# Combine weights turned one iteration earlier and loaded in pairs, and pair 14's low part moved to VectorE

## The chip, the cores and the metric

The kernel runs on the 8 cores of one Trainium2 chip. Each core takes two of the 16 batches and does the whole computation for them with all weights; the cores exchange nothing. The time is device microseconds of the slowest core. It is the median of several runs: 74.31 us before the change (three runs, 73.94 to 74.40).

## What is computed

The reference is a gated cross-attention followed by a mixture of eight experts, both as residual branches on x (16 x 128 tokens, width 128). The change touches the second branch only. Cut to it:

```python
probs = jax.nn.softmax(x @ Wg + bg, axis=-1)
top_v, top_i = jax.lax.top_k(probs, 2)
top_v = top_v / (top_v.sum(axis=-1, keepdims=True) + 1e-06)
combine = jnp.einsum('bsk,bske->bse', top_v, jax.nn.one_hot(top_i, 8))
for e in range(8):
    h = jax.nn.silu(x @ W1[e] + b1[e]) * (x @ W3[e] + b3[e])       # width 512
    out = out + combine[..., e:e+1] * (h @ W2[e] + b2[e])
x = x + tanh(g_ffn) * out
```

Every expert is computed for every token, and the combine weights (two per token are not zero) are applied afterwards.

## The kernel before, in words

**Layout.** Activations are held turned: 128 features on the partitions, T = 256 tokens (two batches of 128) along the free axis. An expert's 512 hidden features are four blocks of 128. Two blocks make a *pair*; there are PAIRS = 16 pairs, t = 0 to 15, and expert e owns pairs 2e and 2e + 1.

**Precision.** For experts 1 to 7 a product is made of three matmuls in fp32r (`three`, L691 to L695): high x high, low x high, high x low. So each weight and each hidden activation is split into a high part, made by a cast on ScalarE (`w_hi`, `hh`), and a low part, the difference (`w_lo`, `hl`). The low part of weights is made on GpSimd. The low part of the hidden activations, `hl`, is made on GpSimd for even t, and on VectorE for odd t (`on_vector`, `low`). Expert 0 and the last pair, t = 15, use plain fp32 and need no parts.

**One pair** goes through these steps: `up_gate(t)` on TensorE (12 matmuls into two PSUM banks), `silu(t)` on ScalarE (two activations, bank to `hf`), `hidden(t)` on VectorE (two instructions, (gate + b3) x silu), `high(t)` on ScalarE, `low(t)` on VectorE or the L307 subtraction on GpSimd, and `down(t)` on TensorE (6 matmuls, or 2 in plain fp32). down adds an expert's two pairs into the bank `y_ps[e]`: bank 6 for even e, bank 7 for odd e, columns 0 to 255.

**The order** is the order in which each engine's code is written. All engines but SyncE run a loop over t = 0 to 15. TensorE runs ahead by LAG = 3: up_gate(t + 3), then down(t). ScalarE: silu(t), high(t - 1), a weight cast. VectorE: hidden(t), low(t - 1), and at t = 6, 7, 9, 11, 13, 15 the weighing of the experts 0 to 5 (`weigh`: y_ps[e] x weight row, then `add`). The weighing of expert e frees its bank: down of pair 2e waits for the weighing of expert e - 2 (`y_read`, L902). After the loop VectorE weighs expert 6 and, in halves, expert 7 (`weigh_last`, L644 to L656), and the output goes out.

**The combine weights.** The router runs on VectorE as 13 steps (L597 to L615) spread between the `hidden` calls; the last one writes `cw`, tokens on the partitions. TensorE turns it into PSUM (`cT_ps`, L924), ScalarE copies it to SBUF (`cT`, L432), SyncE writes cT to HBM (`c_rows`, L249) and reads each of the eight rows back, broadcast to 128 partitions, into `cbc` (L254). `weigh(e)` waits for row e (`c_in[e]`). cT also enters a small product with the biases b2.

**Rings of buffers.** up(3) and up(4) write the bank that silu(t - 3) reads, and from t = 5 on up(t) writes the one that silu(t - 2) reads; `hf` has four slots.

Of the kernel before, what the change touches and what calls it, by code (L numbers as in the profile page):

```python
# [8 lines left out]
NB = BATCHES // CORES  # L9
P = 128  # L10
D = 128
T = NB * P
# [5 lines left out]
EXPERTS = 8  # L18
# [11 lines left out]
EP = FB // 2  # L30
# [55 lines left out]
def build(nc, in_a, in_b, in_g, in_w, c_rows, out):  # L86
# [3 lines left out]
    with ExitStack() as stack:  # L90
# [50 lines left out]
        e12, cw = sb("e12", [P, NB, 2, EXPERTS]), sb("cw", [P, NB, EXPERTS])  # L141
# [21 lines left out]
        cT_ps, acc_ps = bank[6][0:EXPERTS, T:2 * T], bank[3][:, 0:T]  # L163
# [45 lines left out]
        ROUTED = 13  # L209
# [15 lines left out]
        def on_vector(t):  # L225
            return EP <= t < PAIRS - 1 and t % 2 == 1
# [9 lines left out]
        def _(sp):  # L236
# [14 lines left out]
            for e in range(EXPERTS):  # L251
                if e:
                    sp.wait_ge(c_in[e - 1], 16)
                sp.dma_start(cbc[:, e, :], c_rows[e:e + 1, :].to_broadcast([P, T])).then_inc(c_in[e], 16)  # L254
# [58 lines left out]
        def _(act):  # L313
# [112 lines left out]
            for t in range(PAIRS):  # L426
                silu(t)
                if t > EP:
                    high(t - 1)
                if t == 4:  # L430
                    act.wait_ge(cT_full, 1)
                    nc.scalar.copy(cT[:, :], cT_ps).then_inc(cT_done, 1)  # L432
                for _ in range(EARLY_CASTS if t < EP else 1):
                    if late:
                        split_hi(*late.pop(0))

        @block.vector
        def _(dve):
# [152 lines left out]

            def after_exp():
                dve.wait_ge(ex_done, 1)
                return ve.tensor_reduce(s4[:, :], ex, AX.X, ALU.add)

            pairs = [P, NB, 2, EXPERTS]
# [14 lines left out]
                lambda: ve.tensor_tensor(e12[:, :, :, :], iota.unsqueeze(1).unsqueeze(1).to_broadcast(pairs),  # L611
                                         topf.unsqueeze(3).to_broadcast(pairs), ALU.is_equal),
                lambda: ve.tensor_tensor(cw1, e12[:, :, 0, :], wide(topv[:, :, 0], EXPERTS), ALU.mult),
                lambda: ve.tensor_tensor(cw2[:, :, :], e12[:, :, 1, :], wide(topv[:, :, 1], EXPERTS), ALU.mult),
# [62 lines left out]
            for t in range(PAIRS):  # L677
                hidden(t)
                if on_vector(t - 1):
                    low(t - 1)  # L680
# [9 lines left out]
        def _(pe):  # L690
# [228 lines left out]
            for t in range(PAIRS):  # L919
                if t == 2:  # L920
# [5 lines left out]
                if t + LAG < PAIRS:  # L926
                    up_gate(t + LAG)
                down(t)
                if t == 2:
                    pe.wait_ge(cT_done, 1)  # L930
# [64 lines left out]
```

## Time and profile before

| what | us |
|---|---|
| median of three runs | 74.31 |
| the profiled execution | 73.97 |
| its span on the slowest core (core 3) | 72.4 |
| spans of the eight cores | 69.7, 67.9, 70.2, 72.4, 69.1, 70.7, 69.0, 70.3 |
| busy on core 3: TensorE matmuls, VectorE, ScalarE, GpSimd | 61.5, 42.2, 45.2, 40.2 |

The profiled execution takes 1.57 us more than core 3's span; that part lies around the first and the last instruction. Each core's trace has its own time zero, at the start of its span. A busy time says little by itself: an engine that is idle may be waiting, and only the wait that ends last at some point moves the end. The rows further down are therefore read for what released each step.

### The profile page before, as it was taken

What the parts mean: (1) busy time and instruction counts of PE and PEld (TensorE: products, weight loads), DVE (VectorE), ACT (ScalarE), POOL (GpSimd) and SP (SyncE); (2) the same over time, 40 slices, a digit from 0 to 9 for tenths busy, and PEclk for the clock granted to TensorE, in tenths of its full rate; (3) what the DMA queues carried; (4) which work ended last, traced back from release to release, by engine and by line L of the source; (5) the groups of instructions that cost most, each with busy time, mean ns of one, the idle gap of its engine ahead of it and who ended that gap; (6) DMA issues with size and microseconds to landing.
All of it is one profiled execution on the core that took longest, in us unless ns stands there. A gap on an engine that the chain in (4) does not pass through costs nothing.

```text
span 72.4 us, 1987 instructions; the slowest of 8 cores (67.9 to 72.4 us)
## 1 busy us (share of the span) xinstructions
PE 61.5 (85%) x551; PEld 52.7 (73%) x551; DVE 42.2 (58%) x129; ACT 45.2 (62%) x107; POOL 40.2 (56%) x46
## 2 busy tenths in 40 slices
PE   0799999999999889999999990599899999994600
PEld 0689954346798659999987990599799999993400
DVE  3914587863455534787747480803979778868040
ACT  1564868875570584899999988058498755670000
POOL 4800063600670389949879999992099994215000
PEclk9999999999999999999999999999999999999999
DMA  0734987887889776867910013061304022130302
GB/s 0 191 102 95 285 171 214 160 271 157 258 156 288 215 187 148 294 195 213 196 46 9 1 36 41 4 58 11 72 9 77 11 62 44 28 69 13 68 9 72
DMA packets 5499, 8.21 MB, mean 113 GB/s; under 512 B 744, under 2 KB 2288, under 8 KB 5488
## 3 DMA queue, kind: packets, MB, share of 16 engines
q1 hardware_dynamic: 5344, 8.07, 45.5%
q8 instruction: 5, 0.08, 0.5%
q14 instruction: 6, 0.05, 0.3%
q10 hardware_dynamic: 144, 0.00, 0.1%
HBM read 7.93 MB, written 0.14 MB: 112 GB/s over the span
## 4 chain that ended last, share of the span: by engine, by line
PE 45%; DMA 41%; DVE 4%; issue 4%; ACT 2%; SPq 0%; DVEq 0%; ACTq 0%
DMA wide<-c_rows 39%; PE bank L698 37%; PE bank L694 2%; PE bank L693 2%; PE bank L695 2%; DMA c_rows<-cT 2%; DVE rden L540 1%; ACT hh L422 1%; PE bank L743 1%; DVE filler L451 1%; DVE early L656 1%; PE bank L786 1%; ACT wide L411 1%; DVE x L557 0%; DVE oT L543 0%
## 5 line engine op out<-in xcount | busy, mean ns | idle before, releaser
L268 POOL TENSOR_TENSOR w_lo<-w_raw,w_hi 128x512 fp32r<-128x512 f32 (+1 forms) x21 | 25.9, 1259 | 6.2 <-DVE w_hi L547 4.4
L411 ACT ACTIVATE wide<-bank,b_sb 128x256 f32<-128x256 f32 x32 | 13.5, 479 | 6.7 <-PE bank L695 6.7
L693 PE MATMUL bank<-x2h,w_hi 128*128 128x256 f32 x56 | 16.2, 289 | 0.2 <-DVE hl L641 0.2
L694 PE MATMUL bank<-x2h,w_lo 128*128 128x256 f32 x56 | 15.6, 279 | 0.0
L695 PE MATMUL bank<-x2l,w_hi 128*128 128x256 f32 x56 | 15.6, 279 | 0.0
L307 POOL TENSOR_TENSOR hl<-wide,hh 128x512 fp32r<-128x512 f32 (+1 forms) x8 | 9.2, 1151 | 8.0 <-ACT hh L422 7.9
L326 ACT CAST w_hi<-w_raw 128x512 fp32r<-128x512 f32 (+1 forms) x19 | 11.5, 615 | 0.0
L693 PEld LDWEIGHTS bank<-x2h,w_hi 128*128 128x128 f32 x56 | 10.5, 188 | 0.8 <-issue 0.7
L631 DVE SCALAR_TENSOR_TENSOR wide<-bank,b_sb,wide 128x256 f32<-128x256 f32 x20 | 8.7, 478 | 3.6 <-PE bank L695 2.3
L694 PEld LDWEIGHTS bank<-x2h,w_lo 128*128 128x128 f32 x56 | 10.5, 188 | 0.0
L695 PEld LDWEIGHTS bank<-x2l,w_hi 128*128 128x128 f32 x56 | 10.5, 187 | 0.0
L693 PE MATMUL bank<-hh,w_hi 128*128 128x256 f32 x26 | 7.5, 289 | 3.4 <-DVE early L664 2.4
L693 PEld LDWEIGHTS bank<-hh,w_hi 128*128 128x128 f32 x26 | 4.9, 188 | 3.9 <-issue 3.9
L694 PE MATMUL bank<-hh,w_lo 128*128 128x256 f32 x26 | 7.3, 281 | 0.0
L695 PE MATMUL bank<-hl,w_hi 128*128 128x256 f32 x26 | 7.3, 281 | 0.0
L698 PE MATMUL bank<-filler 128*128 128x256 f32 (+1 forms) x12 | 5.2, 588 | 2.2 <-DVE bias_k L456 2.2
L631 DVE SCALAR_TENSOR_TENSOR bank<-bank,b_sb,wide 128x256 f32<-128x256 f32 x12 | 5.3, 487 | 1.3 <-ACT wide L411 0.7
L664 DVE TENSOR_TENSOR early<-bank,wide 128x256 f32<-128x256 f32 x7 | 3.0, 421 | 5.2 <-DMA wide<-c_rows 5.2
L364 ACT ACTIVATE wide<-bank 77x512 f32<-77x512 f32 x8 | 4.3, 591 | 2.4 <-PE bank L698 2.4
L698 PEld LDWEIGHTS bank<-filler 128*128 128x128 f32 x12 | 2.9, 259 | 3.5 <-issue 3.1
L422 ACT CAST hh<-wide 128x512 fp32r<-128x512 f32 (+1 forms) x8 | 4.4, 576 | 0.9 <-DVE wide L631 0.9
L695 PEld LDWEIGHTS bank<-hl,w_hi 128*128 128x128 f32 x26 | 4.9, 189 | 0.0
(148 smaller groups left out, 113.6 us busy)
## 6 DMA issues: line engine op xcount, KB each, us to landing
w_raw<-in_w SPq DMA_DIRECT2D x24, 256.0 KB, 3.8
wide<-c_rows SPq DMA_DIRECT2D x8, 128.0 KB, 3.2
a_sb<-in_a SPq DMA_DIRECT2D x1, 270.0 KB, 2.8
a_sb<-in_a SPq DMA_DIRECT2D x1, 128.0 KB, 2.9
out_T<-early SPq DMA_DIRECT2D x1, 128.0 KB, 1.7
b_sb<-in_b SPq DMA_DIRECT2D x1, 116.0 KB, 4.0
wp_sb<-in_b SPq DMA_DIRECT2D x4, 16.0 KB
gates<-in_g ACTq DMA_DIRECT2D x1, 1.0 KB, 3.0
```

The source lines that it names most:

```text
L268: nc.gpsimd.tensor_tensor(w_lo[:, slot(e), s], w_raw[:, e, s], w_hi[:, slot(e), s].bitcast(f32), ALU.subtract).then_inc(lo_done[e], 1)
L307: nc.gpsimd.tensor_tensor(hl[:, t % HB, s], hf[:, t % FFB, s], hh[:, t % HB, s].bitcast(f32), ALU.subtract).then_inc(hl_done, units)
L326: nc.scalar.copy(w_hi[:, slot(e), s], w_raw[:, e, s]).then_inc(hi_done[e], 1)
L364: nc.scalar.activation(probs[:, b, r, :], score[b][r][0:KEYS, :], ACT.Exp).then_inc(probs_done, 1)
L411: nc.scalar.activation(hf[:, t % FFB, k * T:(k + 1) * T], up[t][:, k * T:(k + 1) * T], ACT.Silu, bias=b1[:, 2 * t + k:2 * t + k + 1]).then ...
L422: nc.scalar.copy(hh[:, t % HB, s], gate[t][:, s] if on_vector(t) else hf[:, t % FFB, s]).then_inc(hh_done, units)
L631: ve.scalar_tensor_tensor(out=gate[t][:, s] if on_vector(t) else hf[:, t % FFB, s], in0=gate[t][:, s], scalar=b3[:, 2 * t + k:2 * t + k + ...
L664: ve.tensor_tensor(yt[:, e % 2, :], y_ps[e], cbc[:, e, :], ALU.mult).then_inc(y_read, 1)
L693: nc.tensor.matmul(dst, a_hi, b_hi, start=start, stop=False)
L694: nc.tensor.matmul(dst, a_lo, b_hi, start=False, stop=False)
L695: return nc.tensor.matmul(dst, a_hi, b_lo, start=False, stop=stop)
L698: return nc.tensor.matmul(dst, a, b, start=start, stop=stop, **more)
```

## The change

It has four parts.

1. *Router.* The steps 10 to 12 (a comparison and two products) become one step of a memset and four scalar_tensor_tensor instructions, one for each batch and pick. The router has 11 steps, and its last one now runs ahead of hidden(2).
2. *Turning and copying.* TensorE turns cw at t = 1, between up_gate(4) and down(1), and not at t = 2 ahead of up_gate(5). The result goes to bank 7 and not to bank 6, and TensorE waits for the copy ahead of down(2), which is the first to write bank 7. ScalarE copies it at t = 2, after the cast that follows silu(2), and not at t = 4 after high(3).
3. *Loading.* Broadcast e waits for the landing of row e - 2 and not of row e - 1, so that two are in flight.
4. *Pair 14.* Its low part is made on VectorE (`on_vector(14)` is true). hidden(14) leaves its result in the gate bank; high(14) and low(14) stand ahead of silu(15) and hidden(15), and GpSimd has no part in it.

```diff
-        ROUTED = 13
+        ROUTED = 11
...
         def on_vector(t):
-            return EP <= t < PAIRS - 1 and t % 2 == 1
+            return EP <= t < PAIRS - 1 and (t % 2 == 1 or t == PAIRS - 2)
...
-        cT_ps, acc_ps = bank[6][0:EXPERTS, T:2 * T], bank[3][:, 0:T]
+        cT_ps, acc_ps = bank[7][0:EXPERTS, T:2 * T], bank[3][:, 0:T]
...
             for e in range(EXPERTS):
-                if e:
-                    sp.wait_ge(c_in[e - 1], 16)
+                if e >= 2:
+                    sp.wait_ge(c_in[e - 2], 16)
                 sp.dma_start(cbc[:, e, :], c_rows[e:e + 1, :].to_broadcast([P, T])).then_inc(c_in[e], 16)
...
             for t in range(PAIRS):
+                if t == PAIRS - 1:
+                    high(t - 1)
                 silu(t)
-                if t > EP:
+                if EP < t < PAIRS - 1:
                     high(t - 1)
-                if t == 4:
-                    act.wait_ge(cT_full, 1)
-                    nc.scalar.copy(cT[:, :], cT_ps).then_inc(cT_done, 1)
                 for _ in range(EARLY_CASTS if t < EP else 1):
                     if late:
                         split_hi(*late.pop(0))
+                if t == 2:
+                    act.wait_ge(cT_full, 1)
+                    nc.scalar.copy(cT[:, :], cT_ps).then_inc(cT_done, 1)
...
+            def each_pick(op):
+                hold()
+                for b in range(NB):
+                    for k in range(2):
+                        ins = op(b, k)
+                return ins
...
-                lambda: ve.tensor_tensor(e12[:, :, :, :], iota.unsqueeze(1).unsqueeze(1).to_broadcast(pairs),
-                                         topf.unsqueeze(3).to_broadcast(pairs), ALU.is_equal),
-                lambda: ve.tensor_tensor(cw1, e12[:, :, 0, :], wide(topv[:, :, 0], EXPERTS), ALU.mult),
-                lambda: ve.tensor_tensor(cw2[:, :, :], e12[:, :, 1, :], wide(topv[:, :, 1], EXPERTS), ALU.mult),
+                lambda: each_pick(lambda b, k: ve.scalar_tensor_tensor(
+                    out=(cw1, cw2)[k][:, b, :], in0=iota, scalar=topf[:, b, k:k + 1],
+                    in1=topv[:, b, k:k + 1].to_broadcast([P, EXPERTS]), op0=ALU.is_equal, op1=ALU.mult)),
...
             for t in range(PAIRS):
+                if t == PAIRS - 1:
+                    low(t - 1)
                 hidden(t)
-                if on_vector(t - 1):
+                if on_vector(t - 1) and t < PAIRS - 1:
                     low(t - 1)
...
             for t in range(PAIRS):
-                if t == 2:
+                if t + LAG < PAIRS:
+                    up_gate(t + LAG)
+                if t == 1:
                     pe.wait_ge(route_step, ROUTED)
                     pe.wait_ge(silu_done, 6)
                     for b in range(NB):
                         ins = nc.tensor.transpose(cT_ps[:, cols(b)], cw[:, b, :], ident)
                     ins.then_inc(cT_full, 1)
-                if t + LAG < PAIRS:
-                    up_gate(t + LAG)
+                if t == 2:
+                    pe.wait_ge(cT_done, 1)
                 down(t)
                 if t == 2:
-                    pe.wait_ge(cT_done, 1)
                     mm(acc_ps, b2, cT[:, :], start=False, skip_group_check=True).then_inc(base_full, 1)
```

TensorE, around t = 1 and t = 2. The first row is the end of up_gate(4); down(1) is the pair of matmuls from `wide` (hf) into bank 6; then come the two transposes of cw, up_gate(5) into banks 0 and 2, down(2) into bank 7 and the bias product from cT. Before:

```order
L695 MATMUL bank5<-x2l,w_hi 128x256
L698 MATMUL bank6<-wide,w_raw 128x256 [waits h_done] x2
L924 MATMUL bank6<-ident_sb,cw 8x128 [waits route_step,silu_done]
L924 MATMUL bank6<-ident_sb,cw 8x128
L693 MATMUL bank0<-x2h,w_hi 128x256 [waits silu_done]
...
L693 MATMUL bank7<-hh,w_hi 128x256 [waits hi1_done,lo_done1,hl_done]
...
L698 MATMUL bank3<-cT,b_sb 128x256 [waits cT_done]
```

The same place in the changed kernel:

```order
L704 MATMUL bank5<-x2l,w_hi 128x256
L935 MATMUL bank7<-ident_sb,cw 8x128 [waits route_step,silu_done]
L935 MATMUL bank7<-ident_sb,cw 8x128
L707 MATMUL bank6<-wide,w_raw 128x256 [waits h_done] x2
L702 MATMUL bank0<-x2h,w_hi 128x256 [waits silu_done]
...
L702 MATMUL bank7<-hh,w_hi 128x256 [waits cT_done,hi1_done,lo_done1,hl_done]
...
L707 MATMUL bank3<-cT,b_sb 128x256
```

The transposes have moved ahead of down(1), and the wait for the copy from the bias product to down(2).

ScalarE, as a difference, at two places: after silu(2) (bank 7), the cast of a weight and silu(3) (bank 0), high(2), silu(4) (bank 1), high(3); and at the end of the loop silu(14) (bank 1), high(13) from bank 5, high(14), silu(15) (bank 0).

```order
 L411 ACTIVATE wide<-bank7,b_sb 128x256 x2
 L326 CAST w_hi<-w_raw 128x512
+L437 COPY cT<-bank7 8x256
 L411 ACTIVATE wide<-bank0,b_sb 128x256 x2
...
 L422 CAST hh<-bank4 128x512
-L432 COPY cT<-bank6 8x256
 L326 CAST w_hi<-w_raw 128x512
...
 L422 CAST hh<-bank5 128x512
+L422 CAST hh<-bank2 128x512
 L411 ACTIVATE wide<-bank0,b_sb 128x256 x2
-L422 CAST hh<-wide 128x512
```

The copy of cT has moved up past silu(3), high(2), a cast, silu(4) and high(3); high(14) reads its bank and stands ahead of silu(15).

VectorE at the end of the loop. hidden(14) is the pair that reads bank 2, low(13) the `hl` from bank 5, hidden(15) the pair that reads bank 4, and then comes the weighing of expert 5 from bank 7. Before:

```order
L631 SCALAR_TENSOR_TENSOR wide<-bank2,b_sb,wide 128x256 [waits gate_full,silu_done]
L631 SCALAR_TENSOR_TENSOR wide<-bank2,b_sb,wide 128x256 [waits silu_done]
L641 TENSOR_TENSOR hl<-bank5,hh 128x512 [waits hh_done,down_done]
L631 SCALAR_TENSOR_TENSOR wide<-bank4,b_sb,wide 128x256 [waits gate_full,silu_done]
L631 SCALAR_TENSOR_TENSOR wide<-bank4,b_sb,wide 128x256 [waits silu_done]
L664 TENSOR_TENSOR early<-bank7,wide 128x256 [waits down_done,c_in5,acc_done]
```

The same place in the changed kernel:

```order
L638 SCALAR_TENSOR_TENSOR bank2<-bank2,b_sb,wide 128x256 [waits gate_full,silu_done]
L638 SCALAR_TENSOR_TENSOR bank2<-bank2,b_sb,wide 128x256 [waits silu_done]
L648 TENSOR_TENSOR hl<-bank5,hh 128x512 [waits hh_done,down_done]
L648 TENSOR_TENSOR hl<-bank2,hh 128x512 [waits hh_done,down_done]
L638 SCALAR_TENSOR_TENSOR wide<-bank4,b_sb,wide 128x256 [waits gate_full,silu_done]
L638 SCALAR_TENSOR_TENSOR wide<-bank4,b_sb,wide 128x256 [waits silu_done]
L671 TENSOR_TENSOR early<-bank7,wide 128x256 [waits down_done,c_in5,acc_done]
```

One more subtraction, low(14), stands ahead of hidden(15) and of the weighing of expert 5.

## Rows read from the trace of the kernel before

**Rows 1.** The page, part 4: shares of the chain that ended last, by engine.

```profile
PE 45%; DMA 41%; DVE 4%; issue 4%; ACT 2%; SPq 0%; DVEq 0%; ACTq 0%
```

**Rows 2.** Spans and mean granted TensorE clock of two cores (all eight were listed).

```profile
core 1: 67.9 us, clock 0.992
...
core 3: 72.4 us, clock 1.000
```

**Rows 3.** The chain of core 3: start us, us, what.

```profile
38.81 1.39 DMA c_rows<-cT
...
40.26 5.00 DMA wide<-c_rows
...
45.32 4.40 DMA wide<-c_rows
...
66.25 3.04 DMA wide<-c_rows
```

**Rows 4.** Timeline of core 3, VectorE: start, us, engine line op out<-in [idle <-releaser].

```profile
35.51 0.16 DVE L615 TENSOR_TENSOR cw<-bank,cw 128x16 f32<-128x16 f32 x1
...
41.65 0.88 DVE L631 SCALAR_TENSOR_TENSOR wide<-bank,b_sb,wide 128x256 f32<-128x256 f32 x2 [1.03 <-PE bank L695]
42.44 0.68 DVE L641 TENSOR_TENSOR hl<-bank,hh 128x512 fp32r<-128x512 f32 x1
45.36 0.42 DVE L664 TENSOR_TENSOR early<-bank,wide 128x256 f32<-128x256 f32 x1 [2.23 <-DMA wide<-c_rows]
...
62.01 0.88 DVE L631 SCALAR_TENSOR_TENSOR wide<-bank,b_sb,wide 128x256 f32<-128x256 f32 x2 [0.32 <-PE bank L695]
...
64.13 0.88 DVE L631 SCALAR_TENSOR_TENSOR wide<-bank,b_sb,wide 128x256 f32<-128x256 f32 x2 [0.65 <-PE bank L695]
64.92 0.41 DVE L664 TENSOR_TENSOR early<-bank,wide 128x256 f32<-128x256 f32 x1
...
69.39 0.49 DVE L651 TENSOR_TENSOR early<-bank,wide 128x128 f32<-128x128 f32 x2 [2.43 <-DMA wide<-c_rows]
```

**Rows 5.** Timeline of core 1, VectorE: weighings of expert 0 and of the last.

```profile
42.59 0.42 DVE L664 TENSOR_TENSOR early<-bank,wide 128x256 f32<-128x256 f32 x1
...
64.92 0.49 DVE L651 TENSOR_TENSOR early<-bank,wide 128x128 f32<-128x128 f32 x2 [1.49 <-PE bank L698]
```

**Rows 6.** Timeline of core 3, TensorE.

```profile
35.87 1.03 PE L698 MATMUL bank<-wide,w_raw 128*128 128x256 f32 x4
36.74 0.38 PE L924 MATMUL bank<-ident_sb,cw 128*8 128x128 f32 x2
...
46.03 0.36 PE L693 MATMUL bank<-hh,w_hi 128*128 128x256 f32 x1 [2.45 <-DVE early L664]
...
66.31 0.36 PE L693 MATMUL bank<-hh,w_hi 128*128 128x256 f32 x1 [0.93 <-POOL hl L307]
```

**Rows 7.** Timeline of core 3, ScalarE.

```profile
34.84 0.65 ACT L326 CAST w_hi<-w_raw 128x512 fp32r<-128x512 f32 x1
35.35 0.88 ACT L411 ACTIVATE wide<-bank,b_sb 128x256 f32<-128x256 f32 x2
...
38.39 0.36 ACT L432 COPY cT<-bank 8x256 f32<-8x256 f32 x1
...
40.93 0.83 ACT L411 ACTIVATE wide<-bank,b_sb 128x256 f32<-128x256 f32 x2
...
62.01 0.59 ACT L422 CAST hh<-bank 128x512 fp32r<-128x512 f32 x1
63.40 0.84 ACT L411 ACTIVATE wide<-bank,b_sb 128x256 f32<-128x256 f32 x2 [0.81 <-PE bank L695]
```

**Rows 8.** Timeline of core 3, GpSimd.

```profile
36.66 1.43 POOL L307 TENSOR_TENSOR hl<-wide,hh 128x256 fp32r<-128x256 f32 x2 [0.78 <-ACT hh L422]
38.05 3.79 POOL L268 TENSOR_TENSOR w_lo<-w_raw,w_hi 128x512 fp32r<-128x512 f32 x3
41.80 1.31 POOL L307 TENSOR_TENSOR hl<-wide,hh 128x512 fp32r<-128x512 f32 x1
```

More of the change, by code:

```diff
@@ L140, in build @@
         top, topi = sb("top", [P, NB, 8]), sb("topi", [P, NB, 8], u32)
-        e12, cw = sb("e12", [P, NB, 2, EXPERTS]), sb("cw", [P, NB, EXPERTS])
+        cw = sb("cw", [P, NB, EXPERTS])
         cT = sb("cT", [EXPERTS, T])
@@ L594, in after_exp @@
                 return ve.tensor_reduce(s4[:, :], ex, AX.X, ALU.add)
-            pairs = [P, NB, 2, EXPERTS]
             router = [
```

## Prediction

> **What bounds the kernel now.** I read the spans of the cores first. Core 3 is the slowest with 72.4 us and core 1 the fastest with 67.9 us [rows 2], so I ask what core 3 waits for and core 1 does not. The page's chain puts 41% of core 3's span on DMA, beside 45% on TensorE [rows 1]. The chain in order of time shows which transfer: the copy of cT ends, cT goes to HBM in 1.39 us, and then the eight broadcasts of its rows follow one another, each issued when the one before has landed, the first at 40.26 and the last at 66.25, landing at 69.29 [rows 3]. The first two take 5.00 and 4.40 us. The final weighing begins at 69.39, right after the last row [rows 4].
>
> The row chain hurts core 3 in two places. First, row 0 lands at 45.26. The weighing of expert 0 starts at 45.36 [rows 4], and TensorE, whose product down(4) reuses that expert's bank, idles 2.45 us and resumes at 46.03, 0.67 us after the weighing started [rows 6]. Second, later rows are late too. From the weighing of expert 0 to the final weighing core 3 takes 69.39 - 45.36 = 24.03 us [rows 4], while core 1, whose final weighing is released by TensorE, takes 64.92 - 42.59 = 22.33 us [rows 5]. So 22.33 us is what TensorE's own work needs from there, tail stall included, and 24.03 - 22.33 = 1.70 us on core 3 is waiting for rows 1 to 7.
>
> At the tail there is a third wait: down(14) starts at 66.31 on TensorE after an idle 0.93 us, released by GpSimd's low part hl [rows 6].
>
> All sums are made against the profiled execution: 73.97 us, of which 72.4 is core 3's span and 1.57 lies around it. The median of the three runs is 74.31, 0.34 above it.
>
> **Fused selection on VectorE.** Three instructions before the last sum become a memset and four tiny ones; no step is left between hidden(2) and hidden(3). Even the old last step, at 35.51, was over before TensorE's new need at 35.87 [rows 4, 6], so I cost it at nothing. The cover is large: the consumer of hidden(2), high(2), moves later on ScalarE anyway (next part). Without that cover it would cost at most the extra two tiny instructions, about 0.16 us each by the old last step [rows 4].
>
> **Transposes an iteration sooner.** They now stand where down(1) began, at 35.87, and take 0.38 us, so cT is in PSUM at about 36.25 [rows 6]. ScalarE reaches its copy after the cast of 34.84, which ends at 35.5 [rows 7]; it waits about 0.8 us. The copy takes 0.36 us [rows 7] and ends near 36.7 instead of 38.75: **2.05 us sooner**. The write to HBM ends near 38.15 (36.75 + 1.39), and rows 0 and 1 are issued at about 38.2. With the flight of 5.00 us that core 3 saw, row 0 lands at 43.2.
>
> **What is queued behind the new wait.** On ScalarE stands silu(3), which began at 35.35 [rows 7] and now begins at 36.6, 1.25 us later. The old copy's place gives back about 0.3, so silu(6) moves from 40.93 to 41.9. Who waits for that: TensorE's up_gate(5) reuses the bank of silu(3), and waits some 0.4 to 0.7 us; hidden(6) on VectorE comes now 41.65 - 40.93 = 0.72 us behind silu(6), where TensorE and not silu released it; I take 0.6, so 42.5; low(5) follows 0.79 behind it (42.44 - 41.65), at 43.3, and with its 0.68 us the weighing of expert 0 can begin at **44.0** [rows 4, 7]. GpSimd is the other way: hl(4) began at 41.80 at the end of an unbroken queue that starts with high(2), so it shifts by 1.25 to 43.05 and ends at 44.36 [rows 8]. Both fit down(4) at about 44.67 (44.0 + 0.67), where it was 46.03. The path has moved from the row to the engines' queues: **1.36 us** gained on core 3.
>
> **Two rows at a time.** No row of this trace has two broadcasts in flight, so I bound it: nothing extra (row 0 lands at 43.2, hidden behind 44.0) and fully shared, where both land after 5.00 + 4.40 = 9.4 us, at 47.6 [rows 3]. I take a value near the first, up to a microsecond more, since core 1 shows no congestion at that time: its row 0 was there for a weighing at 42.59 [rows 5]. In pairs all rows are in by about 38.2 + 9.4 + 3 x 3.04 = 57 even at the shared price for the first two, far ahead of a final weighing near 66. So the **1.70 us** of later waits goes.
>
> One page speaks against this part. The Trainium skill, "DMA: Bandwidth & Descriptors", section "Latency and other measured facts", says that a DMA's completion cost grows with the load on HBM and shrinks when it is light. Core 3's trace agrees in tendency: 5.00 and 4.40 us for the first two rows, 3.04 for the last [rows 3]. By that rule rows issued 2 us sooner and in pairs fly longer, which is the first rival below.
>
> **Low part of pair 14 on VectorE.** hidden(14) ends at 62.89; high(14) now stands ahead of silu(15), takes about 0.59 us like high(13) and ends near 63.6; silu(15), at 63.40 before, hardly moves [rows 4, 7]. low(14) takes 0.68 us, to about 64.3, so hidden(15) starts at 64.3 instead of 64.13 and the weighing of expert 5 at 65.1 instead of 64.92 [rows 4]. That weighing is what is late next: down(14) writes the bank that it reads. 65.1 + 0.67 = 65.77 against 66.31 [rows 6]: **0.54 us** gained, not the whole GpSimd stall. All times here are in the old frame.
>
> **Sum for core 3.** Weighing of expert 0 at 44.0, plus 22.33 - 0.54 = 21.79, gives a final weighing at 65.8. From there to the end of the span stays 72.4 - 69.39 = 3.0 us: 68.8. With 1.57 around it: 70.4, that is 73.97 - (1.36 + 1.70 + 0.54) = 70.37. Relative to the median 74.31 the same gain gives 70.7. The 0.34 is spread of landing times that should partly go too, so I predict **70.5 us**.
>
> **Rivals.**
> A. *The pair shares the path.* Row 0 lands later than 43.9. Every microsecond beyond costs one. Halfway between my bounds, at 45.5, the time is 71.9 to 72.2. Fully shared, at 47.6: weighing at 47.7, plus 21.79, 3.0 and 1.57 gives 74.1, no change. For it: 5.00 and 4.40 us on core 3 [rows 3]. Against: core 1 [rows 5].
> B. *The earlier wait on ScalarE goes deeper.* If TensorE reaches the transposes late, or hl(6), queued behind hl(4) on GpSimd, no longer keeps ahead of down(6), the 1.25 us is paid a second time: 71.6 to 72. For it: GpSimd has no gap after 36.66 until hl(4) [rows 8]. Against: TensorE must itself do two iterations between those products.
> C. *The delay on ScalarE is hidden*, and the weighing of expert 0 starts as soon as row 0 is in, at 43.3 and not at 44.0: 69.8, or 69.4 with the whole idle 0.93 us of the tail gone [rows 6].
> D. *Slower.* The same place as A, but row 0's flight grows beyond what both flights add up to now. The gain is used up when the weighing of expert 0 starts at 69.39 - 21.79 = 47.6, that is a flight of 9.3 us from 38.2 in the fast frame; over 1% (0.75 us) slower from a flight of some 10.1 us on, and a flight of 11 us gives 75.7. For it: nothing above 5.00 us is seen for a row. Against: a pair that merely shares ends at 9.4.
> E. *It doesn't do what it says*: core 3's excess is its slow transfers and not their being one after another. Then the serial wait would only shorten by the 2.05 us earlier start: 71.9. This needs the pairs to bring nothing, and is A's half-way price with another cause; I count it there.
>
> **Chances.** Forecast (69.8 to 71.3) 0.62; A and E 0.20, of which 0.05 near 74; B 0.08; C 0.06; D 0.04. The range of 8 in 10 reaches from 69.5 to 72.2. A measurement of this kernel can tell about 1% from no change. Faster by over 1% holds for the forecast, B, C and three quarters of A: 0.91. Within 1%: 0.05. Slower: 0.04.
>
> **What the profile of the changed kernel would show.** The copy of cT on ScalarE near 36.7, behind a wait of 0.8 us released by the transposes; silu(3) 1.2 us later; a short wait on TensorE ahead of up_gate(5). Rows 0 and 1 issued within half a microsecond near 38.2, landing at 43 to 44, and the last row before 57. down(4) at about 44.7, released by VectorE or GpSimd. No wait for a row after that and a chain that holds no broadcasts at the end. low(14) on VectorE, and down(14) released by the weighing of expert 5. All cores within about 1 us of each other. The prediction is wrong if row 0 lands after 45, if the chain still runs through the broadcasts at its end, or if TensorE waits for GpSimd in down(6).

## The result and the profile after

| | before | changed |
|---|---|---|
| median of 4 runs, us | 74.36 (73.94 to 80.68) | 70.78 (70.57 to 71.84) |
| median of the counted runs, us (how many) | 74.31 (3) | 70.70 (3) |
| ratio of the counted runs | | 0.9528, 95% interval 0.9469 to 0.9587 |
| profiled execution, us | 73.97 | 70.70 |
| span of its slowest core, us | 72.4 (core 3) | 69.1 (core 7) |

The forecast was 70.5 us, between 69.5 and 72.2, and faster by over 1% with a chance of 0.91. The kernel became 4.7% faster, at 70.78 us. Some executions of every kernel take some per cent longer, mostly with a lower granted TensorE clock on some cores, so the ratios, and the medians called "counted", leave them out (on the chip of the first four experiments two to four of the cores 0 to 3 were near 0.90 in every execution: the total times there say little, and the steps are read from cores 4 to 7).

The gain was smaller on other chips. On one where the changed kernel ran again later, the counted medians were 72.90 us before (3 runs) and 70.92 changed (2 runs), ratio 0.9726 (0.9556 to 0.9897). On another, the changed kernel with the old selection steps, which cost nothing (below), had 70.52 us (2 runs) for 71.83 before (3 runs). So the changed kernel takes much the same time on all three, and it is the kernel before that was slower on the chip of the forecast.

Spans of some cores after, which answer to [rows 2]:

```profile
core 0: 69.0 us, clock 1.000
core 1: 68.0 us, clock 0.991
...
core 3: 68.7 us, clock 0.998
...
core 7: 69.1 us, clock 1.000
```

Core 3 went from 72.4 to 68.7 us. The eight cores ended within 1.1 us of each other, where it was 4.5.

The page after, part 4: shares of the chain that ended last, by engine and then by line. It answers to [rows 1].

```profile
DMA 53%; PE 29%; SPq 8%; DVE 3%; issue 3%; DVEq 0%
DMA w_raw<-in_w 45%; PE bank L702 10%; PE bank L704 9%; PE bank L703 9%; DMA wide<-c_rows 5%; SPq L241 4%; DMA c_rows<-cT 4%; SPq L247 2%; PE bank L707 1%; DVE early L671 1%; DVE wide L638 1%; SPq L239 1%; DVE early L663 1%; SPq L238 1%; SPq L237 1%
```

A reader who stops at "DMA 53%" would think that nothing was won, as it was 41%. The second line shows what that DMA is now: 45% are weight loads ahead of the write of cT, and the broadcasts of rows have 5%, one row. The chain of core 7 around that row (start us, us, what) shows how the two are joined; it answers to [rows 3]:

```profile
31.67 5.74 DMA w_raw<-in_w
...
37.47 0.33 SPq L247
...
37.89 2.54 DMA c_rows<-cT
...
40.49 3.62 DMA wide<-c_rows
...
44.20 0.44 DVE early L671
...
44.87 0.36 PE bank L702
```

On this core SyncE was still in its weight loads: the last one has to wait for an earlier load, which took 5.74 us, and only then comes the write of cT. The write left at 37.89 and took 2.54 us, and row 0 landed at 44.11. There is one row in this chain, and TensorE after it, which idled 1.04 us ahead of down(4) on this core.

Core 3 is the one that the sum was made for. Its ScalarE, around the copy of cT (start us, us, engine line op out<-in, idle before it and its releaser), answers to [rows 7]:

```profile
34.49 0.65 ACT L326 CAST w_hi<-w_raw 128x512 fp32r<-128x512 f32 x1
36.00 0.36 ACT L437 COPY cT<-bank 8x256 f32<-8x256 f32 x1 [0.86 <-PE bank L935]
36.27 0.82 ACT L411 ACTIVATE wide<-bank,b_sb 128x256 f32<-128x256 f32 x2
...
41.58 0.82 ACT L411 ACTIVATE wide<-bank,b_sb 128x256 f32<-128x256 f32 x2
```

The copy now stands behind a wait of 0.86 us for the transposes, and silu(3) behind the copy; silu(6) is the last row. Core 3's VectorE, which answers to [rows 4]:

```profile
34.14 0.17 DVE L622 TENSOR_TENSOR cw<-bank,cw 128x16 f32<-128x16 f32 x1
...
42.15 0.88 DVE L638 SCALAR_TENSOR_TENSOR wide<-bank,b_sb,wide 128x256 f32<-128x256 f32 x2 [0.87 <-ACT wide L411]
42.97 0.69 DVE L648 TENSOR_TENSOR hl<-bank,hh 128x512 fp32r<-128x512 f32 x1
43.57 0.41 DVE L671 TENSOR_TENSOR early<-bank,wide 128x256 f32<-128x256 f32 x1
...
61.32 0.69 DVE L648 TENSOR_TENSOR hl<-bank,hh 128x512 fp32r<-128x512 f32 x1 [0.26 <-ACT hh L422]
61.93 0.87 DVE L638 SCALAR_TENSOR_TENSOR wide<-bank,b_sb,wide 128x256 f32<-128x256 f32 x2
62.71 0.41 DVE L671 TENSOR_TENSOR early<-bank,wide 128x256 f32<-128x256 f32 x1
...
65.44 0.49 DVE L658 TENSOR_TENSOR early<-bank,wide 128x128 f32<-128x128 f32 x2 [0.79 <-PE bank L707]
```

The weighing of expert 0, at 43.57, has no wait in brackets any more: it follows hidden(6) and low(5) in its own queue, and the wait ahead of those is for silu(6) on ScalarE. The final weighing, at 65.44, is released by TensorE and not by a row. Core 3's TensorE, which answers to [rows 6]:

```profile
35.53 0.38 PE L935 MATMUL bank<-ident_sb,cw 128*8 128x128 f32 x2
35.75 1.03 PE L707 MATMUL bank<-wide,w_raw 128*128 128x256 f32 x4
37.23 0.36 PE L702 MATMUL bank<-x2h,w_hi 128*128 128x256 f32 x1 [0.46 <-ACT wide L411]
...
44.24 0.35 PE L702 MATMUL bank<-hh,w_hi 128*128 128x256 f32 x1 [0.17 <-issue]
...
63.38 0.36 PE L702 MATMUL bank<-hh,w_hi 128*128 128x256 f32 x1 [0.39 <-DVE early L671]
```

The idle 2.45 us ahead of down(4) is down to 0.17 (44.24), the one ahead of down(14) from 0.93 to 0.39, and a new one of 0.46 stands ahead of up_gate(5).

Two distances describe a core from here on, as both are free of how early the core got going: from the transposes to the weighing of expert 0 (8.04 us on core 3: 43.57 - 35.53), and from there to the final weighing (21.87: 65.44 - 43.57). After the change the first is 8.04 to 8.06 us on seven cores, and 8.92 on core 7 with its late row. The second is 21.83 to 21.91 on all eight.

### The profile page after: what moved, and what is told of

Same layout as the page of the kernel before. It is cut to its first block, busy times and chain, and to the rows that moved or that the text cites. A ratio compares the mean times of both kernels' runs of the same rounds, so it can differ in the third digit from the quotient of the medians.

```text
span 69.1 us, 1986 instructions; the slowest of 8 cores (68.0 to 69.1 us)
## 1 busy us (share of the span) xinstructions
PE 60.7 (88%) x551; PEld 51.9 (75%) x551; DVE 43.0 (62%) x132; ACT 45.1 (65%) x107; POOL 39.0 (56%) x45
## 4 chain that ended last, share of the span: by engine, by line
DMA 53%; PE 29%; SPq 8%; DVE 3%; issue 3%; DVEq 0%
DMA w_raw<-in_w 45%; PE bank L702 10%; PE bank L704 9%; PE bank L703 9%; DMA wide<-c_rows 5%; SPq L241 4%; DMA c_rows<-cT 4%; SPq L247 2%; PE bank L707 1%; DVE early L671 1%; DVE wide L638 1%; SPq L239 1%; DVE early L663 1%; SPq L238 1%; SPq L237 1%
## 5 line engine op out<-in xcount | busy, mean ns | idle before, releaser
L307 POOL TENSOR_TENSOR hl<-wide,hh 128x512 fp32r<-128x512 f32 (+1 forms) x7 | 7.9, 1141 | 3.8 <-ACT hh L422 3.8
L638 DVE SCALAR_TENSOR_TENSOR wide<-bank,b_sb,wide 128x256 f32<-128x256 f32 x18 | 7.9, 479 | 3.1 <-ACT wide L411 1.8
L638 DVE SCALAR_TENSOR_TENSOR bank<-bank,b_sb,wide 128x256 f32<-128x256 f32 x14 | 6.2, 487 | 4.1 <-PE bank L704 2.3
L648 DVE TENSOR_TENSOR hl<-bank,hh 128x512 fp32r<-128x512 f32 x7 | 4.8, 685 | 0.3 <-ACT hh L422 0.3
L703 PEld LDWEIGHTS bank<-hh,w_lo 128*128 128x128 f32 x26 | 4.9, 188 | 0.0
```

The lines of the kernel that those rows point to most:

```text
L307: nc.gpsimd.tensor_tensor(hl[:, t % HB, s], hf[:, t % FFB, s], hh[:, t % HB, s].bitcast(f32), ALU.subtract).then_inc(hl_done, units)
L638: ve.scalar_tensor_tensor(out=gate[t][:, s] if on_vector(t) else hf[:, t % FFB, s], in0=gate[t][:, s], scalar=b3[:, 2 * t + k:2 * t + k + ...
L648: ve.tensor_tensor(hl[:, t % HB, :], gate[t][:, :], hh[:, t % HB, :].bitcast(f32), ALU.subtract).then_inc(low_done, 1)
L703: nc.tensor.matmul(dst, a_lo, b_hi, start=False, stop=False)
```

## The experiments

Ratios are against runs of the kernel before on the same chip. "Base" says which kernel an edit is made in. The first four experiments share one chip, the next three (from the separate selection to the last weight loads) a second, and the rest a third.

**Pairs alone.** Base: the kernel before.

```diff
             for e in range(EXPERTS):
-                if e:
-                    sp.wait_ge(c_in[e - 1], 16)
+                if e >= 2:
+                    sp.wait_ge(c_in[e - 2], 16)
```

> The kernel before with nothing changed but the pairs: broadcast e waits for row e - 2. My account: row 0 still lands about 45 on the slowest core, so down(4) stays near 46 and only the waits for rows 1 to 7 (1.70 us on core 3) go; the time is 74.36 - 1.7 = 72.7 us and no chain ends on a broadcast. If two broadcasts in flight share the path, row 0 lands up to 4.4 us later and the time is 74 to 76. If the early start does all of the work and pairs none, 74.4.

Measured: median 74.37 us (before there: 74.2), so the 72.7 us of the account did not come. On cores 4 to 7 the weighing of expert 0 still waited for row 0, 1.20 to 2.13 us, and began at 44.16 to 45.40. From there to the final weighing it took 22.32, 22.22, 23.78 and 22.23 us. Core 4's VectorE:

```profile
45.37 0.42 DVE L664 TENSOR_TENSOR early<-bank,wide 128x256 f32<-128x256 f32 x1 [2.11 <-DMA wide<-c_rows]
...
67.69 0.49 DVE L651 TENSOR_TENSOR early<-bank,wide 128x128 f32<-128x128 f32 x2 [1.49 <-PE bank L698]
```

So the pairs take away the waits for later rows (no final weighing waits for one), and can't touch the wait for row 0. Core 6's 23.78 has another cause. Its TensorE idled about 2 us ahead of down(4):

```profile
45.87 0.52 PE L693 MATMUL bank<-hh,w_hi 128*128 128x256 f32 x1 [2.01 <-DVE early L664]
```

and the table by stretches of the same core (from:to and length in us; busy share of PE, PEld, DVE, ACT, POOL; granted clock; DMA share; GB/s) shows what it came back to:

```profile
44.00:45.00 1.00, 0.00 (x0) 0.00 (x0) 0.00 (x0) 1.00 (x3) 1.00 (x2) 1.00 0.51 179
45.00:46.00 1.00, 0.13 (x1) 0.17 (x2) 0.64 (x2) 0.17 (x1) 1.00 (x2) 0.95 0.00 1
46.00:47.00 1.00, 1.00 (x5) 1.00 (x6) 1.00 (x4) 0.00 (x0) 1.00 (x1) 0.50 0.21 59
...
48.00:49.00 1.00, 1.00 (x7) 1.00 (x7) 0.00 (x0) 0.11 (x1) 1.00 (x2) 0.50 0.16 39
49.00:50.00 1.00, 1.00 (x9) 1.00 (x9) 0.05 (x1) 1.00 (x3) 0.53 (x1) 0.84 0.29 76
```

The granted clock is 0.50, that is 1.2 GHz, from the restart to somewhere in the slice from 49, with TensorE busy throughout, and the core is 1.5 us behind its neighbours (23.78 - 22.3). Cores 4 and 5 idled longer, 2.32 and 2.34 us, and kept 1.00, as core 3 of before did with its 2.45. So a wait of this length sometimes has a second price. The change takes away this wait on most cores, but not all stretches at the low clock: in the later run of the changed kernel core 7 had a granted clock of 0.72 between 20 and 22 us, long before the transposes.

**The changed kernel with serial rows.** Base: changed, the edit above turned round.

> The changed kernel with its rows loaded one after another again. My account: on a core with transfers as slow as core 3 had before, row 7 lands at 69.29 - 2.05 = 67.2, past the final weighing at 66, and the time is about 71.9 us, 1.1 over the changed kernel. Rival: an early start alone is enough (eight flights of 3.1 us after 40.5 end at 65.6 even on the core whose rows start last), and the time is that of the changed kernel, 70.8.

Measured: median 73.36 us; cores 4 to 7: 8.04 to 8.06 us to the weighing of expert 0, and 21.86 to 21.89 from there. Both are those of the changed kernel with pairs, and no final weighing waits for a row. On these four cores the pairs bring nothing. Core 0, with a granted clock of 0.81 from 40 to 65 us, drew the longest chain of rows of all runs: start of the first row's issue, us to the end of the last one's.

```profile
37.78 27.02 SPq L254 DMA_DIRECT2D wide<-c_rows  x8
```

Its last row landed at 67.45 and its final weighing began at 68.11, released by TensorE. That the row did not hold it is owed to the lower clock: 21.88 us after its weighing of expert 0 (43.99) would have been 65.87, before the row was in.

**The changed kernel with the old tail.** Base: changed, with the three edits for pair 14 (`on_vector`, high(14), low(14)) taken back.

> The changed kernel with pair 14's low part back on GpSimd and the order of high(14) and low(14) as before. My account: down(14) waits again for GpSimd, 0.54 us later than for the weighing of expert 5, so 71.3 us, with an idle time of about 0.9 us ahead of down(14). Rival: the move bought nothing because the weighing of expert 5 came later by as much, 70.8.

Measured: median 74.01 us, set by cores 0 to 3; cores 4 to 7 took 22.36, 22.42, 22.36 and 22.43 us from weighing to weighing. That is 0.5 more than 21.88. Core 4 around down(14):

```profile
62.77 1.27 POOL L307 TENSOR_TENSOR hl<-wide,hh 128x512 fp32r<-128x512 f32 x1 [2.99 <-ACT hh L422]
62.81 0.41 DVE L669 TENSOR_TENSOR early<-bank,wide 128x256 f32<-128x256 f32 x1
...
64.19 0.35 PE L698 MATMUL bank<-hh,w_hi 128*128 128x256 f32 x1 [0.91 <-DVE early L669]
```

The idle time ahead of down(14) is 0.91 us again, where the changed kernel has 0.38 or 0.39. The last row names VectorE as the releaser, as it does on seven cores of before, but the rows above it show that it is GpSimd: the low part ended at 64.04 (62.77 + 1.27), 0.15 us ahead of down(14), while the weighing of expert 5, begun at 62.81, would have let it start at 63.48 (0.67 later, as elsewhere).

**The new tail alone.** Base: the kernel before, with those three edits.

> The kernel before with pair 14's low part on VectorE alone. My account: down(14) starts 0.54 us sooner on every core, but on the slowest core the final weighing waits for row 7 (1.70 us of waits for rows), so the time stays within 0.2 us of 74.36; only the spans of cores whose rows are in time fall by 0.5. Rival: the terms add whatever the rows do, 73.8.

Measured: median 73.66 us (before there: 74.2). From weighing to weighing 22.20, 23.69, 22.44 and 21.81 us. The idle time ahead of down(14) is 0.41 us on core 7, but on cores 4 to 6 the final weighing then waits for the last row (1.17, 2.15, 1.49 us). Only on core 7, where TensorE releases it, does the whole 0.5 us show. The total fell by 0.54 us all the same, as cores 0 to 3 set it there: on them TensorE, made late by the lower clock, releases the final weighing, 24.12 or 24.13 us after that of expert 0, where the pairs alone had 24.74 or 24.75. The tail's gain is real, and reaches the end only where the rows are in.

**Separate selection.** Base: changed, with the three old instructions in place of the fused step and ROUTED = 13.

> The changed kernel with the router's 13 steps of before, the last of them after hidden(2). I costed the fused selection at nothing: the old last step ended before TensorE reaches the transposes (35.67 against 35.87 before; the transposes now start at 35.53 on core 3, after hidden(2) that starts at 34.37 and takes 0.8), so 70.8 us, at most 0.2 more. Rival: the combine weights now come after TensorE is ready, each 0.1 us of lateness is paid on TensorE and ScalarE, and the time is 71.1 or more.

Measured: median 71.31 us, counted 70.52 (two runs, 70.3 and 70.73); 8.04 to 8.05 us to the weighing on seven cores, and 21.73 to 21.82 from there on all eight, where the changed kernel has 21.83 to 21.91. Its core 7: the last routing step at 35.77, 0.16 long, and the transposes at 36.34, which wait for nothing. The fused step is worth nothing here, by its cover of 0.4 us.

**The copy behind silu(3).** Base: changed.

```diff
                 silu(t)
+                if t == 3:
+                    act.wait_ge(cT_full, 1)
+                    nc.scalar.copy(cT[:, :], cT_ps).then_inc(cT_done, 1)
...
-                if t == 2:
-                    act.wait_ge(cT_full, 1)
-                    nc.scalar.copy(cT[:, :], cT_ps).then_inc(cT_done, 1)
```

> The changed kernel with the copy of cT one place later on ScalarE, after silu(3). If ScalarE's wait of 0.86 us for the transposes is what holds the weighing of expert 0 (through silu(6), hidden(6), low(5)), that weighing comes about 0.9 us sooner on cores whose row 0 is in by then, TensorE no longer waits 0.46 us ahead of up_gate(5), and the time is 70.0 to 70.4; on a core whose row 0 lands at 44.1, like core 7, nothing is gained. If ScalarE's wait is hidden, 70.8. If row 0 leads everywhere, it gets about 0.1 worse.

Measured: median 69.97 us (69.53 to 70.5), ratio 0.9701 to before (0.9585 to 0.9816), 0.55 below the counted median of the last one on the same chip (70.52), which has the changed kernel's order. ScalarE of core 3, whose transposes began at 36.60:

```profile
36.07 0.88 ACT L411 ACTIVATE wide<-bank,b_sb 128x256 f32<-128x256 f32 x2
37.07 0.36 ACT L432 COPY cT<-bank 8x256 f32<-8x256 f32 x1
37.34 0.70 ACT L422 CAST hh<-wide 128x256 fp32r<-128x256 f32 x2
```

silu(3) fills what was the wait of 0.86 us, and the copy still begins 0.47 after the transposes (37.07 - 36.60), as in the changed kernel (36.00 - 35.53). From the transposes to the weighing of expert 0 seven cores take 7.33 or 7.34 us and not 8.05, and the idle time ahead of up_gate(5) is gone. So ScalarE's queue, and not row 0, set that place in the changed kernel, and 0.71 us of it was to be had. Core 7 waited 1.10 us for row 0, which flew 5.79 us: the row is next in line.

**The last weight loads behind the first rows**, in two forms. Base: changed; the first form on its own, then together with the copy behind silu(3).

```diff
-            for n, (e, k) in enumerate(LOADS):
+            def load(n):
+                e, k = LOADS[n]
...
+            for n in range(len(LOADS) - NCH):
+                load(n)
...
                 sp.dma_start(cbc[:, e, :], c_rows[e:e + 1, :].to_broadcast([P, T])).then_inc(c_in[e], 16)
+                if e == 1:
+                    for n in range(len(LOADS) - NCH, len(LOADS)):
+                        load(n)
```

> The changed kernel with SyncE issuing the three weight loads of expert 7 after rows 0 and 1 and not ahead of cT. If the queue of SyncE is what made core 7's rows late (cT issued at 37.89 and landing after 2.5 us, instead of 36.2 and 1.4), row 0 is in by 42 on every core, no core waits for it, and the slowest core's span is near 69.0 (that of core 0, which waits for VectorE): 70.6 us, 0 to 0.3 below the changed kernel. Rival: the three loads now collide with the rows or come late for their casts, 71 or more.

> The copy of cT after silu(3) and the loads of expert 7 after rows 0 and 1, together. If ScalarE's wait and the row's landing are the two things that hold the weighing of expert 0, it starts 0.8 to 0.9 us sooner on all cores: 69.9 us. If either is not, the time is that of the better of the two alone, 70.3 to 70.8.

Measured: 70.95 us (ratio 0.9884, 0.9761 to 1.0007) and 70.81 us (counted 70.76; 0.9831, 0.9704 to 0.9958), the second 0.79 above the copy's move alone (69.97) in counted runs. The chain of core 7 of the first form:

```profile
36.67 1.40 DMA c_rows<-cT
...
38.13 6.16 DMA wide<-c_rows
...
44.38 0.43 DVE early L678
```

The cause that was meant is cured: on all cores the first row is issued 1.37 to 1.46 us after the write left, and no write waits for a load. But row 0, issued 0.9 us ahead of three loads of 256 KB, now flies 6.16 us (over the cores 4.7 to 6.2, median 5.5; with the loads ahead, on the same chip, median 3.9 in the separate selection and 4.8 in the copy's move). In the second form five cores wait for it, 0.42 to 1.03 us. The delay has only changed its place in the queue.

**The early start alone.** Base: changed, with serial rows and the old tail; what is left is the fused step and the transposes and the copy of cT an iteration sooner.

> The kernel before with the fused selection and the earlier turning and copy, but with serial rows and pair 14's low part on GpSimd. If the early start does it all except for the tail, the final weighing comes 22.35 us after that of expert 0 on every core and the time is 0.45 us over the changed kernel, 71.2. If pairs are needed, some core's final weighing waits for row 7 and the time is 71.9 to 72.4.

Measured: median 71.61 us, ratio 0.981 (0.9714 to 0.9906). 8.04 to 8.06 us to the weighing of expert 0 and 22.41 to 22.43 from there, on all eight cores. VectorE of core 6, the slowest:

```profile
44.58 0.41 DVE L669 TENSOR_TENSOR early<-bank,wide 128x256 f32<-128x256 f32 x1
...
47.20 0.42 DVE L669 TENSOR_TENSOR early<-bank,wide 128x256 f32<-128x256 f32 x1 [0.81 <-DMA wide<-c_rows]
...
67.01 0.49 DVE L656 TENSOR_TENSOR early<-bank,wide 128x128 f32<-128x128 f32 x2 [1.51 <-PE bank L703]
```

Row 1 is late by 0.81 us and nobody behind it minds; the final weighing is released by TensorE. Where the chain of rows is no longer than the 21.6 to 24.1 us of these eight cores (from the first row's issue to the last one's), one part of the change takes away both row waits of before. The total is 0.69 above the changed kernel there (counted 70.92), of which the old tail is 0.5.

**The changed kernel, and with serial rows, once more** on that chip.

> The changed kernel itself, beside the other kernels of this call on one chip. From the turning of the weights to the weighing of expert 0: 8.05 us where VectorE's queue holds it; from there to the final weighing 21.9 us; time 70.8 us.

> The changed kernel with its rows loaded one after another, beside the changed kernel on the same chip. What the first run of it showed (the final weighing 21.9 us after that of expert 0, as with pairs, and the last row issued at 58 to 62) says that the early start alone is enough: the time is within 0.3 us of the changed kernel. My prediction's account gave the pairs 1.1 to 1.7 us: then 71.9 to 72.5.

Measured: changed 71.50 us (70.69 to 71.98), counted 70.92, ratio 0.9726 (0.9556 to 0.9897); serial 72.38 us (70.94 to 75.05), of which one run alone is counted, 70.94. So the totals do not tell the two kernels apart, and the traces have to. In the changed kernel three cores wait for row 0 a little (8.61, 8.25, 8.51 us to the weighing), and none waits with its final weighing for a row (21.84 to 21.91). In the serial one seven cores take 21.83 to 21.92 us, two of them released by the last row just in time, and core 5 takes 23.52, at a granted clock of 1.00 from 20 to 65 us. Its chain:

```profile
38.43 4.67 DMA wide<-c_rows
...
43.16 4.21 DMA wide<-c_rows
...
64.31 3.15 DMA wide<-c_rows
...
67.56 0.10 DVE early L658
```

Its rows 0 and 1 took 4.67 and 4.21 us, close to the 5.00 and 4.40 of [rows 3], and the last row landed 1.6 us after the weighing could have begun (23.52 - 21.88). In this execution that cost little, since core 6, late for another reason, had a span of 70.3 us beside core 5's 70.5. How long the chain of serial rows is on a core can be read from SyncE's timeline: start of the first row's issue, us to the end of the last row's issue, so nearly to the landing of row 6. Core 3 of before:

```profile
40.26 26.32 SPq L254 DMA_DIRECT2D wide<-c_rows  x8
```

Core 5 of the changed kernel with serial rows:

```profile
38.43 26.21 SPq L254 DMA_DIRECT2D wide<-c_rows  x8
```

Core 3 of the changed kernel, with pairs:

```profile
37.89 11.16 SPq L254 DMA_DIRECT2D wide<-c_rows  x8
```

The other seven cores of before have 21.54 to 24.82 us in the same row, and from weighing to weighing 22.33 to 22.77 us. The other seven of this run have 21.29 to 24.57, and the early start alone 21.60 to 24.11 on all eight. So the chain of core 3 of before was no property of the kernel but the longest of its execution's eight. Of 24 cores with serial rows and an early start (three executions) two drew such a one: core 5 here, where it cost 1.6 us, and core 0 of the first serial run (27.02 us), where the lower clock hid it. With pairs the issues end after 9.97 to 13.00 us, and after up to 15.85 in the later run of the changed kernel, whose last row landed at 58.83 at the latest, over 6 us ahead of the final weighing: such a draw does not reach the end.

**The loads behind row 3.** Base: the copy behind silu(3), with the split of the loads above and `if e == 3:` in place of `if e == 1:`.

> The changed kernel with the copy of cT after silu(3) and the loads of expert 7 issued after row 3, so behind the landing of row 1. With the loads right behind rows 0 and 1 the flights of row 0 grew to 5.5 to 6.2 us. If those loads were the cause, row 0 now flies 3 to 4.5 us, no core's weighing of expert 0 waits for a row, it comes 7.35 us after the turning on all cores, and the time is 69.7 us, 1.0 below the changed kernel. If the slow flights of row 0 have another cause, 70.3 or more.

Measured: median 70.25 us (69.89 to 70.62), ratio 0.9635 (0.953 to 0.9739), 0.67 below the changed kernel on the same chip (counted 70.92); between the 69.7 and the 70.3 of the two accounts. All eight cores take 7.33 or 7.34 us to the weighing of expert 0, with no wait for a row, and the spans are 67.5 to 68.8 us. Row 0 flew 3.0 to 4.8 us (median 4.3, after 5.5 with the loads right behind it), and rows 2 and 3, which now have the loads close by, up to 6.4. The margin is thin: on core 7 row 0 landed 0.13 us ahead of the weighing. With the copy behind silu(3) the kernel ran 0.55 and 0.67 us below the changed kernel's order on two chips (counted, 69.97 for 70.52 and 70.25 for 70.92), in keeping with the 0.71 us of the steps, and this form leaves no write behind a load and no core waiting for row 0. It beats both kernels. Whether the move of the loads adds anything to that of the copy, the totals do not show, as the two were not run on one chip.

## Why the prediction was right, and where it was not

**What bounds the kernel.** Right for the first place: with the early start the wait of 2.45 us ahead of down(4) went on core 3, and only core 7 kept one (1.04 us). For the end it was right for core 3, and too much for the kernel (below).

**Fused selection at nothing.** Right: with the separate steps the distances are not longer.

**Transposes sooner, copy at 36.7 behind a wait of 0.8.** Right: copy from 36.00 to 36.36 on a core that ran 0.34 us ahead of the one profiled before (transposes at 35.53 for 35.87), wait 0.86.

**What is queued behind the new wait.** Right, and the step that mattered most. Forecast were 44.0 - 35.87 = 8.13 us from the transposes to the weighing of expert 0; seven cores took 8.04 to 8.06. up_gate(5) waited 0.46 us (0.4 to 0.7 forecast), silu(6) came at 41.58 (41.9, less 0.34). Moving the copy behind silu(3) showed that it is this queue that holds, since the weighing then came 0.71 us sooner. Rival C, that the delay on ScalarE is hidden, is out. So is rival B: TensorE has no second wait of that kind.

**Two rows at a time, no congestion.** Right where it mattered, for row 0, and not for row 1. With rows one at a time and the early start the medians of row 0's flight over eight cores are 3.9 to 4.4 us (three executions), in the changed kernel 3.5 and 4.3 (two). Row 1 flew 3.0 or 3.1 us alone and 3.8 and 4.6 as the second of a pair, about as long as the row 0 beside it; whether row 0 slows it, or that it is issued some 4 us sooner, when row 0 too is slow, no run separates. In the later run of the changed kernel all rows of cores 4 and 5 flew 4.3 to 5.1 us, and the median of all 64 flights was 3.53 us, where the serial kernel on that chip had 3.05. None of this reaches the weighings of experts 1 to 7, since the start is so much sooner: the eight issues of core 3, of which the third waits for row 0, were all out at 49.05 (37.89 + 11.16). On core 3 row 0 flew 3.44 us, where 5.00 was reckoned with, and landed 2.2 us ahead of its weighing; in the later run core 0 issued it at 38.71 and weighed at 44.03, released by it, after a flight of 5.2 us. So 5.00 was a fair value for a slow core. The Trainium skill, "DMA: Bandwidth & Descriptors", section "Latency and other measured facts", says that a DMA costs more to complete the more HBM is loaded; by it rows issued sooner and in pairs would fly longer. The traces agree in tendency for row 1 (3.8 and 4.6 us for 3.0 or 3.1), and for row 0 where three loads of 256 KB were put right behind it (median 5.5 us), but not for row 0 of a pair. Rival A came only in small: of the 16 cores of the changed kernel's two executions four waited for row 0, by 0.2 to 0.87 us, all of them cores on which it was also issued late (3.3 to 5.2 us after the transposes began, where 2.3 is the shortest). D and the fully shared pair are out for this kernel.

**The 1.70 us of later waits. This step missed.** The sum takes 24.03 - 22.33 = 1.70 us off core 3 by the pairs. On core 3 the amount came out (21.87, with the tail), but as the worth of the pairs it holds for a core with a chain like that one's only. Rival E, that serial rows with a start 2.05 us sooner leave 71.9, names the right mechanism for such a core: core 5 of the serial run was late by 1.6 us. On the 19 other cores at full clock no final weighing was late, and for the whole kernel the early start without pairs and without the new tail gave 71.61 us where the changed kernel had 70.92 (counted) on the same chip, 0.69 less with 0.5 of it the tail; with serial rows and the new tail the one counted run had 70.94. The step failed by taking one execution's slowest core for all executions: core 1 was read beside it, but not the six between, whose 22.33 to 22.77 us show at most 0.44 of such waits. As far as these runs show, beside the early start the pairs are worth up to 1.6 us on a core that draws a long chain, and nothing on the others; the early start, costed at 1.36, does the rest of both row waits.

The time of the changed kernel did not suffer, since all parts are in it together and its final weighing waits for TensorE alone. The gain did, and there the hit is in part luck: the forecast of 3.60 us is taken off executions of the kernel before at 73.94 to 74.40 us, of which the profiled one had such a core. On that chip the counted runs gave 3.61 us, on the two others 1.98 (72.90 to 70.92) and 1.31 (71.83 to 70.52), because the kernel before was faster there. Why its three executions on the first chip all lay near 74 is not shown, as only one execution was profiled.

**SyncE's queue. A step that was not made.** The working has the write of cT leave as soon as the copy ends, and take 1.39 us. On core 7 it left 1.8 us after the copy ended (36.11 to 37.89), held by a weight load that stood ahead in SyncE's queue, and took 2.54 us; on cores 5 and 6 row 0 was issued 2.5 and 2.6 us after the write. That cost core 7 0.87 us (8.92 - 8.05). In this execution it is 0.1 of the result, as core 0 with no wait at all ends at 69.0. In the later run the three cores that waited for row 0 had 2.4, 3.0 and 3.2 us from the write to row 0. An earlier copy moves toward the end of the weight loads in SyncE's queue, and the working left that out.

**The tail, 0.54 us.** Right in size: down(14) idles 0.39 us and not 0.93, is released by the weighing of expert 5, and against the same kernel with the old tail (22.36 to 22.43 us) the changed one needs 21.88, 0.48 to 0.55 less. Against core 1's 22.33 of before it is 0.45; why that one was up to 0.1 shorter stays open.

**The sum.** The final weighing of core 3 came at 65.44, and 65.8 was forecast, less the 0.34 of that execution: to within 0.02. The span was 68.7 for 68.8. The slowest cores are others now: core 0, whose transposes began at 36.04, half a microsecond behind core 3's, and core 7. The 0.28 us between 70.78 and 70.5 is within the spread of the runs (70.57 to 71.84).

**What stays open.** Why the flight of row 0 varies from 3 to over 6 us between cores and executions; load traffic close by is one cause, shown, and not the only one, as core 3 of before flew 5.00 us. And how often a core draws a long chain: one in eight of before and two in 24 with the early start is all that was seen.

## What to carry to other kernels

When a chain of transfers hurts at several places, test the start of the chain before its spacing: a start 2 us sooner, with nothing else done to the chain, removed the wait at its head on all 20 cores at full clock, and the one at its end on 19 of them. Read a wait on all cores before it goes into a sum, since the slowest core of one execution shows a draw, and a gain counted from it may be half as large on the next chip. Put a copy that has to wait for another engine behind the instruction that would fill the wait, since what is queued behind it pays (0.71 us here, at no delay of the copy). When a step moves earlier, look at what its DMA now meets in the queue that issues it, both ahead of it (a load that waits for another load) and behind it.

## What the runs showed of the hardware

- Of two broadcasts of 128 KB in flight at once the first flew as long as alone (medians of eight cores 3.5 and 4.3 us, alone 3.9 to 4.4), the second longer (3.8 and 4.6 us, alone, and issued some 4 us later, 3.0 or 3.1).
- Loads issued behind a transfer on the same queue can slow it: row 0 took 4.7 to 6.2 us (median of eight cores 5.5) with three loads of 256 KB issued from 0.9 us after it, and 3.2 to 5.8 in the two kernels on that chip with the loads ahead of it (medians 3.9 and 4.8).
- The 8 KB write, from its issue to that of row 0, took 2.5 to 2.6 us on cores 5, 6 and 7 of the changed kernel, where the last weight load landed 2.2 to 2.4 us after the write was issued, and 1.4 to 1.7 on the others, where it landed at most 1.4 us after. With the last three loads moved behind the rows it took 1.37 to 1.46 on all eight.
- An idle TensorE of 2.01 us was followed by a granted clock of 0.50 for over 3 us on one core, at a price of 1.5 us; idle times of 2.32, 2.34 and 2.45 us on others were followed by 1.00.
- A chain of eight broadcasts, each issued when the one before had landed, took 21.3 to 27.0 us from the first issue to the last on the cores of five executions.
